# A three-layer graph convolution on one core: the matmul engine's program written out for all graphs in place of a loop

## The chip, the core and the metric

The kernel runs on one core of a Trainium2 chip. Five engines take part, each with its own program: TensorE (PE in the profile; its weight loads are listed apart as PEld), VectorE (DVE), ScalarE (ACT), GpSimd (POOL) and SyncE (SP), which issues most DMAs. They meet only at semaphores. A letter q behind an engine's name (SPq, PEq) means its sequencer, the part that reads the program and hands instructions to the engine. The metric is the device time of one execution in microseconds.

## The reference

For 16 graphs of 512 nodes with 256 features, three graph convolutions, a residual and a layer norm:

```python
def _gcn_layer(x, adj, W, b):
    support = jnp.einsum('bnf,fh->bnh', x, W)
    return jnp.einsum('bnm,bmh->bnh', adj, support) + b
x = jax.nn.relu(_gcn_layer(batch_graph, adj, W1, b1))
x = jax.nn.relu(_gcn_layer(x, adj, W2, b2))
out = _gcn_layer(x, adj, W3, b3)
# and around it:
x = _layernorm(x + _L0_gnn_ref(x, adj, ...), axis=-1)
```

Shapes: x (16, 512, 256), adj (16, 512, 512), each W (256, 256), all fp32.

## The kernel before

Every fp32 operand of a matmul is split into a coarse part and a remainder (names ending in `_hi` and `_lo`, type fp32r), and every product is made of three matmuls: hi times hi, hi times lo, lo times hi (`three_passes`, lines 320, 321 and 324). ACT writes each `_hi` out of PSUM, DVE each `_lo`. Layer 1 is computed as (adj x) W1, layers 2 and 3 as adj (h W).

TensorE's work on a graph falls into stages, here in the order of the code's `step` (line 462), which works on graph b and on the next one, b + 1, in turn:

- `aggregate(b + 1)`: adj x into the banks `acc_a`; 24 matmuls of 512 columns.
- `hidden2(b)`: layer 2's product with adj into `acc_b`; 24 of 512 columns.
- `dense1(b + 1)`: the product with W1 into `acc_c`; 12 of 512 columns. The last but one of them signals `h1_near_end` (line 323).
- `support3(b)`: h2 times W3 into `acc_a`; 24 of 256 columns. Ahead of it stand three waits: on `h1_near_end`, on `w_lo_ready` (the weights, long there) and on `h2_lo_ready`.
- `support2(b + 1)`: h1 times W2 into `acc_b`; 24 of 256 columns.
- `output(b)`: layer 3's product with adj into `acc_c`; 48 of 256 columns.

That is 156 matmuls in a step, each with its weight load. There are 14 such steps (b = 0 to 13), between a start part (graph 0's first layer, with transposes) and an end part (the rest of graphs 14 and 15). `step(r, u)` takes a round r and a place u in the round; the graph is r * 3 + u (`graph`, line 166).

Before the change, each engine runs steps 0 to 11 as a loop of four rounds (`rounds`, line 174), whose body holds three steps, u = 0, 1, 2, since three buffers of each big tile are used in turn. Steps 12 and 13 are written out behind the loop. In the loop r is a register of the engine, so the values that semaphores are waited for are worked out by register instructions in the program; in the steps written out they are constants. The order of work on each engine is the order in which its code is written. SyncE loads adjacency and x three graphs ahead.

Of the kernel before, what the change touches and what calls it, by code (L numbers as in the profile page):

```python
# [35 lines left out]
SLOTS = 3  # L36
# [8 lines left out]
ENGINE = mybir.EngineType  # L45
# [4 lines left out]
def gcn_resnorm(nc, x, adj, W1, b1, W2, b2, W3, b3, out):  # L50
    B, N, F = x.shape
# [6 lines left out]
    LOOPED = ROUNDS * SLOTS  # L58
# [9 lines left out]
    with ExitStack() as ctx:  # L68
# [97 lines left out]
        def graph(r, u):  # L166

            return r * SLOTS + u
# [5 lines left out]
        def rounds(engine):  # L174


            return nc.Fori(0, ROUNDS, engines=(engine,), hint_back_edge=True)
# [80 lines left out]
        def _(pool):  # L258
# [51 lines left out]
            for _, tiles, _ in LAST_PARTS[2:-1]:  # L310
                mine = slice(tiles.start, tiles.stop)
                nc.gpsimd.tensor_scalar(minus_mean[:, mine], mean_var[:, mine, 0], -1.0, None, ALU.mult
                                        ).then_inc(minus_ready, 1)
# [3 lines left out]
        def _(pe):  # L317
# [47 lines left out]
            def aggregate(r, u):  # L365

                s, c = u % SLOTS, graph(r, u)
                pe.wait_ge(x_lo_ready, c + 1)
                for k in range(MT):
                    aggregate_tile(s, c, k)  # L370
# [12 lines left out]
            def dense1(r, u):  # L383

                c = graph(r, u)
                for h in range(FT):
                    cols = slice(h * P, (h + 1) * P)
                    for k in range(FT):
                        if h == 0:
                            pe.wait_ge(ax_lo_ready, 2 * c + k + 1)  # L390
                        mm = three_passes(acc_c[h][:], w_hi[:, 0, k, cols], w_lo[:, 0, k, cols],
                                          axT_hi[:, k], axT_lo[:, k], k == 0, k == FT - 1,
                                          h1_near_end if h == k == FT - 1 else None)
                    mm.then_inc(h1_done, 1)
# [17 lines left out]
            def support2(r, u):  # L412

                support(acc_b, h1T_hi, h1T_lo, 1, h1_lo_ready, s2_done, graph(r, u), BY_K)

            def support3(r, u, order):

                pe.wait_ge(w_lo_ready, 3)
                support(acc_a, h2T_hi, h2T_lo, 2, h2_lo_ready, s3_done, graph(r, u), order)

            def hidden2(r, u, near_end=None):
                s, b = u % SLOTS, graph(r, u)
                pe.wait_ge(s2_lo_ready, 2 * b + 2)
                for h in range(FT):
                    cols = slice(h * P, (h + 1) * P)
                    for k in range(MT):
                        mm = three_passes(acc_b[h][:], s2_hi[:, k, cols], s2_lo[:, k, cols],
                                          adjT_hi[s][:, k], adjT_lo[s][:, k], k == 0, k == MT - 1,
                                          near_end if h == FT - 1 and k == MT - 1 else None)
                    mm.then_inc(h2_done, 1)  # L430


            def output(r, u, parts):

                s, b = u % SLOTS, graph(r, u)
                pe.wait_ge(s3_lo_ready, 2 * b + 2)
                for _, tiles, acc in parts:
                    for n in tiles:
                        cols = slice(n * P, (n + 1) * P)
                        at = (n - tiles[0]) * F  # L440
                        for k in range(MT):
                            mm = three_passes(acc[:, at:at + F], adjT_hi[s][:, k, cols], adjT_lo[s][:, k, cols],
                                              s3_hi[:, k], s3_lo[:, k], k == 0, k == MT - 1)
                    mm.then_inc(y_done, 1)
# [17 lines left out]
            def step(r, u):  # L462
                aggregate(r, u + 1)
                hidden2(r, u)
                dense1(r, u + 1)

                pe.wait_ge(h1_near_end, graph(r, u + 1) + 1)
                support3(r, u, BY_K)
                support2(r, u + 1)
                output(r, u, HALF_PARTS)  # L470
# [12 lines left out]
            turn_second(2)  # L483
            turn_second(3)
            support2(0, 0)
            with rounds(ENGINE.PE) as r:
                for u in range(SLOTS):
                    step(r, u)
            for b in range(LOOPED, B - 2):
                step(0, b)  # L490

            aggregate(0, B - 1)
# [314 lines left out]
```

## Time and profile before

| | us |
|---|---|
| median of 3 runs | 415.91 |
| the three runs | 414.12, 415.91, 416.34 |
| the profiled execution | 414.4 |
| its span, first to last instruction | 412.6 |
| PE busy in the span | 404.3 (98%) |
| DVE busy | 312.1 (76%) |
| ACT busy | 181.5 (44%) |
| POOL busy | 102.2 (25%) |
| mean granted clock of TensorE | 0.998 |

The profiled execution took 1.8 us more than its span. Busy time of PE is the union of its matmuls, and each matmul is drawn until its modelled end, which overlaps the next one's start; so what tells the pace of PE is the distance between starts, or the length of a stage, and not the length of one matmul.

### The profile page before, as it was taken

What the parts mean: (1) busy time and instruction counts of PE and PEld (TensorE: products, weight loads), DVE (VectorE), ACT (ScalarE), POOL (GpSimd) and SP (SyncE); (2) the same over time, 40 slices, a digit from 0 to 9 for tenths busy, and PEclk for the clock granted to TensorE, in tenths of its full rate; (3) what the DMA queues carried; (4) which work ended last, traced back from release to release, by engine and by line L of the source; (5) the groups of instructions that cost most, each with busy time, mean ns of one, the idle gap of its engine ahead of it and who ended that gap; (6) DMA issues with size and microseconds to landing.
All of it is one profiled execution on the core that took longest, in us unless ns stands there. A gap on an engine that the chain in (4) does not pass through costs nothing.

```text
span 412.6 us, 6977 instructions
## 1 busy us (share of the span) xinstructions
PE 404.3 (98%) x2535; PEld 359.7 (87%) x2535; DVE 312.1 (76%) x649; ACT 181.5 (44%) x301; POOL 102.2 (25%) x77
## 2 busy tenths in 40 slices
PE   8999999999999999999999999999999999999994
PEld 5789989898898989989898898989989898898984
DVE  3765978869687795978869787795978869787545
ACT  3646163361725427163361725426163361725343
POOL 3222302323112232302323122232202323124012
PEclk9999999999999999999999999999999999999999
DMA  8984062260804417061260804418053260201003
GB/s 235 215 165 74 26 143 37 92 112 29 170 4 129 75 51 153 25 147 31 91 112 25 173 5 128 76 51 153 23 129 53 94 112 30 72 2 51 2 2 102
DMA packets 137341, 35.06 MB, mean 85 GB/s; under 512 B 117104, under 2 KB 136816, under 8 KB 137328
## 3 DMA queue, kind: packets, MB, share of 16 engines
q1 hardware_dynamic: 137184, 34.74, 38.3%
q8 instruction: 9, 0.15, 0.2%
q10 hardware_dynamic: 144, 0.13, 0.1%
q14 instruction: 4, 0.03, 0.0%
HBM read 26.48 MB, written 8.39 MB: 85 GB/s over the span
## 4 chain that ended last, share of the span: by engine, by line
PE 94%; DVE 2%; DMA 2%; SPq 1%; issue 0%; POOL 0%; DVEq 0%
PE acc_b L320 11%; PE acc_b L321 11%; PE acc_b L324 11%; PE acc_c L320 10%; PE acc_c L324 10%; PE acc_c L321 10%; PE acc_a L320 5%; PE acc_a L355 5%; PE acc_a L321 5%; PE acc_a L324 5%; PE acc_a L354 5%; PE acc_a L358 5%; DMA adj_raw<-in_adj 2%; SPq L218 0%; PE turned L344 0%; DVE stats L704 0%
## 5 line engine op out<-in xcount | busy, mean ns | idle before, releaser
L263 POOL TENSOR_TENSOR x_lo<-x_rows,x_hi 128x1024 fp32r<-128x1024 f32 x15 | 36.1, 2408 | 156.7 <-DVE x_hi L664 156.7
L320 PE MATMUL acc_c<-s_hi,adjT_hi 128*128 128x256 f32 x248 | 68.9, 278 | 0.3 <-DVE s_lo L637 0.3
L324 PE MATMUL acc_c<-s_hi,adjT_lo 128*128 128x256 f32 x248 | 68.8, 277 | 0.0
L321 PE MATMUL acc_c<-s_lo,adjT_hi 128*128 128x256 f32 x248 | 68.7, 277 | 0.0
L523 ACT ACTIVATE axT_hi<-acc_a 128x512 fp32r<-128x512 f32 x32 | 19.1, 598 | 105.7 <-PE acc_a L324 104.4
L516 ACT ACTIVATE adjT_hi<-turned 128x512 fp32r<-128x512 f32 x62 | 36.8, 599 | 52.8 <-DVE turned L620 48.5
L278 POOL TENSOR_TENSOR rstd<-var_eps,minus_half 128x2 f32<-128x2 f32 x30 | 22.3, 743 | 136.1 <-DVE var_eps L692 136.1
L718 DVE TENSOR_SCALAR y<-y,mean,rstd 128x256 f32<-128x256 f32 x56 | 50.3, 939 | 4.2 <-POOL rstd L278 3.3
L321 PE MATMUL acc_b<-adjT_lo,s_hi 128*128 128x512 f32 x128 | 49.8, 389 | 0.0
L320 PE MATMUL acc_b<-adjT_hi,s_hi 128*128 128x512 f32 x128 | 49.8, 389 | 0.0
L324 PE MATMUL acc_b<-adjT_hi,s_lo 128*128 128x512 f32 x128 | 49.8, 389 | 0.0
L320 PEld LDWEIGHTS acc_c<-s_hi,adjT_hi 128*128 128x128 f32 x248 | 46.5, 188 | 0.7 <-issue 0.4
L321 PEld LDWEIGHTS acc_c<-s_lo,adjT_hi 128*128 128x128 f32 x248 | 46.6, 188 | 0.0
L324 PEld LDWEIGHTS acc_c<-s_hi,adjT_lo 128*128 128x128 f32 x248 | 46.5, 188 | 0.0
L626 DVE TENSOR_TENSOR adjT_lo<-turned,adjT_hi 128x512 fp32r<-128x512 f32 x62 | 40.1, 687 | 4.4 <-ACT adjT_hi L516 2.4
L637 DVE TENSOR_TENSOR h2T_lo<-acc_b,h2T_hi 128x512 fp32r<-128x512 f32 x32 | 22.1, 691 | 26.5 <-ACT h2T_hi L532 26.5
L270 POOL TENSOR_TENSOR x_rows<-x_rows,b_rows 128x1024 f32<-128x1024 f32 x16 | 38.3, 2397 | 1.6 <-DMA b_rows<-in_b 1.6
L637 DVE TENSOR_TENSOR h1T_lo<-acc_c,h1T_hi 128x512 fp32r<-128x512 f32 x32 | 22.1, 692 | 21.3 <-ACT h1T_hi L532 21.3
L637 DVE TENSOR_TENSOR s_lo<-acc_b,s_hi 128x512 fp32r<-128x512 f32 x32 | 22.0, 692 | 21.1 <-ACT s_hi L523 21.0
L354 PE MATMUL acc_a<-adjT_hi,x_hi 128*128 128x512 f32 x96 | 37.7, 393 | 0.0
L355 PE MATMUL acc_a<-adjT_hi,x_lo 128*128 128x512 f32 x96 | 37.6, 391 | 0.0
L320 PE MATMUL acc_a<-w_hi,h2T_hi 128*128 128x256 f32 x128 | 37.0, 289 | 0.0
(90 smaller groups left out, 975.7 us busy)
## 6 DMA issues: line engine op xcount, KB each, us to landing
adj_raw<-in_adj SPq DMA_DIRECT2D x60, 256.0 KB, 4.5
out_y<-y SPq DMA_DIRECT2D x31, 256.0 KB, 2.2
x_rows<-in_x SPq DMA_DIRECT2D x15, 512.0 KB, 3.6
adj_raw<-in_adj SPq DMA_DIRECT2D x1, 1024.0 KB, 7.8
w_raw<-in_W SPq DMA_DIRECT2D x3, 256.0 KB, 5.2
x_rows<-in_x SPq DMA_DIRECT2D x4, 128.0 KB, 4.2
b_rows<-in_b SPq DMA_DIRECT2D x1, 512.0 KB, 11.0
out_y<-y ACTq DMA_DIRECT2D x1, 128.0 KB, 2.7
```

The source lines that it names most:

```text
L263: nc.gpsimd.tensor_tensor(x_lo[:], x_rows[s][:], x_hi[:].bitcast(F32), ALU.subtract).then_inc(x_lo_ready, 1)
L270: nc.gpsimd.tensor_tensor(x_rows[s][:], x_rows[s][:], b3_rows[:], ALU.add).then_inc(x_biased, 1)
L278: nc.gpsimd.tensor_tensor(rstd[:, mine], var_eps[:, mine], minus_half[:, :len(tiles)], ALU.pow).then_inc(rstd_ready, 1)
L320: nc.tensor.matmul(acc, st_hi, mv_hi, start=start, stop=False)
L321: mm = nc.tensor.matmul(acc, st_hi, mv_lo, start=False, stop=False)
L324: return nc.tensor.matmul(acc, st_lo, mv_hi, start=False, stop=stop)
L354: nc.tensor.matmul(acc[:], hi, adjT_hi[s][:, k], start=k == 0, stop=False)
L355: nc.tensor.matmul(acc[:], lo, adjT_hi[s][:, k], start=False, stop=False)
L516: nc.scalar.activation(adjT_hi[u % SLOTS][:, k], source[:], ACT.Copy).then_inc(adjT_hi_ready, 1)
L626: nc.vector.tensor_tensor(adjT_lo[s][:, k], source[:], adjT_hi[s][:, k].bitcast(F32), ALU.subtract).then_inc(adjT_lo_ready, 1)
L637: nc.vector.tensor_tensor(lo[half], acc[half][:], hi[half].bitcast(F32), ALU.subtract).then_inc(lo_ready, 1)
L718: last = nc.vector.tensor_scalar(y[s][:, n], y[s][:, n], mean[:, n:n + 1], rstd[:, n:n + 1], ALU.subtract, ALU.mult)
```

## The change

TensorE's loop goes away. All 14 steps are written out in its program, with constants for b and for the values it waits for. The loops of the other four engines stay as they are, and so do the matmuls, their order and the buffers.

```diff
@@ -483,10 +483,7 @@
             turn_second(2)
             turn_second(3)
             support2(0, 0)
-            with rounds(ENGINE.PE) as r:
-                for u in range(SLOTS):
-                    step(r, u)
-            for b in range(LOOPED, B - 2):
+            for b in range(B - 2):
                 step(0, b)
 
             aggregate(0, B - 1)
```

PE's instructions at the seam between `dense1` and `support3`. In the loop of before, in its first step (u = 0), with the semaphores waited for in brackets:

```order
L320 MATMUL acc_c<-axT_hi,w_hi 128x512
L321 MATMUL acc_c<-axT_lo,w_hi 128x512
L324 MATMUL acc_c<-axT_hi,w_lo 128x512
L404 REGISTER_ALU [waits w_lo_ready,h1_near_end]
L320 MATMUL acc_a<-w_hi,h2T_hi 128x256 [waits h2_lo_ready]
```

The same place in the changed program, in its first step, and alike in every other:

```order
L320 MATMUL acc_c<-axT_hi,w_hi 128x512
L321 MATMUL acc_c<-axT_lo,w_hi 128x512
L324 MATMUL acc_c<-axT_hi,w_lo 128x512
L320 MATMUL acc_a<-w_hi,h2T_hi 128x256 [waits h2_lo_ready,w_lo_ready,h1_near_end]
L321 MATMUL acc_a<-w_lo,h2T_hi 128x256
```

The register instruction of line 404 is gone, and all three waits stand with the first matmul of `support3`. In the loop of before, the steps u = 1 and u = 2 and the written-out steps 12 and 13 already have the second form.

PE's instructions at the end of the loop of before (the last of `output` of step u = 2, the branch, and the first of step 12 behind the loop):

```order
L324 MATMUL acc_c<-s_hi,adjT_lo 128x256
L486 REGISTER_ALU
L486 COMPARE_AND_BRANCH
L354 MATMUL acc_a<-adjT_hi,x_hi 128x512 [waits adjT_hi_ready,x_lo_ready]
L355 MATMUL acc_a<-adjT_hi,x_lo 128x512
```

The seam between two steps in the changed program, where the loop had its branch:

```order
L321 MATMUL acc_c<-s_lo,adjT_hi 128x256
L324 MATMUL acc_c<-s_hi,adjT_lo 128x256
L354 MATMUL acc_a<-adjT_hi,x_hi 128x512 [waits adjT_hi_ready,x_lo_ready]
L355 MATMUL acc_a<-adjT_hi,x_lo 128x512
L354 MATMUL acc_a<-adjT_hi,x_hi 128x512
```

The counting and the branch are gone. The same number of matmuls is executed; the program that holds them is longer by nine steps.

## Rows read from the trace of the kernel before

**Rows 1.** The page: busy time of PE, and the chain that ended last

```profile
PE 404.3 (98%) x2535; PEld 359.7 (87%) x2535; DVE 312.1 (76%) x649; ACT 181.5 (44%) x301; POOL 102.2 (25%) x77
PE 94%; DVE 2%; DMA 2%; SPq 1%; issue 0%; POOL 0%; DVEq 0%
```

**Rows 2.** Waits of PE: line, releaser, us in total, times, longest

```profile
PE acc_a L329 <- DVE zeros L741: 1.2, 1, 1.2
PE turned L335 <- DMA adj_raw<-in_adj: 0.6, 1, 0.6
PE turned L344 <- DMA adj_raw<-in_adj: 0.5, 1, 0.5
PE acc_c L320 <- DVE s_lo L637: 0.3, 1, 0.3
```

**Rows 3.** Windows, one a step: start:end length, PE busy (matmuls), clock, DMA share, GB/s

```profile
21.15:46.25 25.10, 25.10 (x159) 1.00 0.54 96
46.25:70.86 24.61, 24.61 (x159) 1.00 0.41 86
...
95.46:120.56 25.10, 25.10 (x158) 1.00 0.40 84
120.56:145.17 24.61, 24.61 (x159) 1.00 0.40 85
...
318.40:343.01 24.61, 24.61 (x159) 1.00 0.41 87
343.01:367.62 24.61, 24.61 (x159) 1.00 0.14 43
```

**Rows 4.** Windows, PE busy with matmuls into acc_a alone, steps 3 and 4

```profile
95.46:120.56 25.10, 8.71 (x48) 1.00 0.40 84
120.56:145.17 24.61, 8.61 (x49) 1.00 0.40 85
```

**Rows 5.** The same for acc_b

```profile
95.46:120.56 25.10, 8.59 (x48) 1.00 0.40 84
120.56:145.17 24.61, 8.49 (x48) 1.00 0.40 85
```

**Rows 6.** The same for acc_c, steps 3, 4 and 12

```profile
95.46:120.56 25.10, 8.70 (x62) 1.00 0.40 84
120.56:145.17 24.61, 8.49 (x62) 1.00 0.40 85
318.40:343.01 24.61, 8.49 (x62) 1.00 0.41 87
```

**Rows 7.** Timeline of PE, step 3, from dense1 into support3: start, duration, instruction

```profile
108.86 0.39 PE L324 MATMUL acc_c<-axT_hi,w_lo 128*128 128x512 f32 x1
109.16 0.38 PE L320 MATMUL acc_a<-w_hi,h2T_hi 128*128 128x256 f32 x1
```

**Rows 8.** Timeline of PE at the same place of step 4

```profile
133.96 0.39 PE L324 MATMUL acc_c<-axT_hi,w_lo 128*128 128x512 f32 x1
134.19 0.38 PE L320 MATMUL acc_a<-w_hi,h2T_hi 128*128 128x256 f32 x1
```

**Rows 9.** Timeline of PE where the first round's branch lies, step 2 into 3

```profile
95.35 0.28 PE L324 MATMUL acc_c<-s_hi,adjT_lo 128*128 128x256 f32 x1
95.46 0.39 PE L354 MATMUL acc_a<-adjT_hi,x_hi 128*128 128x512 f32 x1
```

**Rows 10.** Instruction fetches, DMA queue 8 (packets, MB, share): the page's row

```profile
q8 instruction: 9, 0.15, 0.2%
```

**Rows 11.** The same queue from 71 to 318 us, inside the loop

```profile
q8 instruction: 1, 0.02, 0.0%
```

**Rows 12.** The same queue from 318 us to the end, behind the loop

```profile
q8 instruction: 5, 0.08, 0.4%
```

**Rows 13.** Timeline of DVE, step 3: the remainders that output reads

```profile
112.21 1.40 DVE L637 TENSOR_TENSOR s_lo<-acc_a,s_hi 128x512 fp32r<-128x512 f32 x2 [0.30 <-ACT s_hi L523]
```

**Rows 14.** Timeline of PE, step 3: the first matmul of output

```profile
114.91 0.28 PE L320 MATMUL acc_c<-s_hi,adjT_hi 128*128 128x256 f32 x1
```

## Prediction, made before the changed kernel was run

> **What bounds the kernel now.** I read the page first. PE is busy for 404.3 of 412.6 us and makes up 94% of the chain that ended last [rows 1]. The list of PE's waits comes next: four waits, 2.6 us in all (1.2 + 0.6 + 0.5 + 0.3), every one in the start part or the end part [rows 2]. In the 14 steps PE waits for no other engine. So the time of the middle is what PE's own program takes, and only two things can change it: the pace at which matmuls follow each other, and stops that the list of waits doesn't count. Busy share can't show a slower pace, since a slower pace reads as busy. I therefore cut the span at the first matmul of `aggregate` in each step, and read the length of each window [rows 3].
>
> The lengths fall into two groups. Steps 0, 3, 6 and 9, the first of each round, take 25.10 us each. The other ten take 24.60 or 24.61, among them the two that stand behind the loop. The difference is 0.49 us, four times, with nothing in between.
>
> **Where the 0.49 us lies.** I split steps 3 and 4 by the bank that the matmuls write. Step 3 is busy longer by 0.10 us in `acc_a`, 0.10 in `acc_b` and 0.21 in `acc_c` [rows 4 to 6]. What is left, about 0.07 us, lies at one seam: from the last matmul of `dense1` to the first of `support3` there are 0.30 us between starts in step 3 (108.86 to 109.16) and 0.23 in step 4 (133.96 to 134.19) [rows 7, 8]. The sum is 0.10 + 0.10 + 0.21 + 0.07 = 0.48.
>
> These pieces fit a single cause. The three stages behind the seam hold 24, 24 and 48 matmuls of 256 columns, 96 in all; 0.41 us over 96 is 4.3 ns for each, in the proportion 1 : 1 : 2 in which the extra is found. Two of those stages can be timed in rows: from the first matmul of `support3` to that of `output` step 3 takes 114.91 - 109.16 = 5.75 us for 48 matmuls [rows 7, 14], 120 ns each; the 48 of `output` take 120.56 - 114.91 = 5.65 [rows 3, 14], 118 ns each. In step 4 they take that less the 4.3 ns. So from the seam to the end of the step, PE runs at a slightly slower pace, and the 512-column matmuls of the next step put an end to it.
>
> At that seam the loop's first step holds an instruction that no other step has: the register instruction of line 404, which waits for `h1_near_end`, a signal given by the last matmul but one before the seam. I read it so: the sequencer normally works ahead of the array, but stands at this instruction until the matmuls ahead of it are nearly done. Its lead is gone, the next matmul comes 0.07 us late, and then each pair of weight load and matmul comes as fast as the sequencer gives it, 118 ns, and not as fast as the array takes it, 113 ns. The 512-column matmuls take longer to run (0.23 us from start to start, rows 8) than to issue, so they give the lead back.
>
> The Trainium skill, "Perfetto Trace Analysis", section "Sequencer-only Instruction (DRAIN, etc)", has such an instruction wait in the sequencer, which is ready for the next one only when it is done; the trace agrees with its 0.07 us and the slower pace behind it. By the opposite reading, a wait that costs only its own gap, the loop's cost would be 4 x 0.07 = 0.3 us.
>
> **The change, part by part.**
>
> Removed: the register instruction with its wait, in steps 0, 3, 6 and 9. The changed program has at this seam the form that steps 12 and 13 have, all waits with the first matmul. Step 12 uses the same buffers as steps 0, 3, 6 and 9 (places in the round count by three), has nearly the same DMA share beside it (0.41 against 0.40), and takes 24.61 us [rows 3]. So each of the four steps should fall from 25.10 to 24.61: 4 x 0.49 = 1.96, with rounding 2.0 us.
>
> Removed: the branch and its counting, four times, and the loop's entry. At the round's end between steps 2 and 3 the start-to-start distance is 0.11 us, the pace of the matmuls before it [rows 9]. The branch is covered by the work queued at PE. Gain: nothing. The remaining register instructions of the loop also stand in steps 1 and 2 of each round, which take what the written-out steps take; gain nothing.
>
> Added: nine more steps of program to fetch. Behind the loop, where the program is straight already, 5 fetches fall in 94.6 us, one in 19 us [rows 12]. Nine steps of 24.6 us, 221 us, at that rate are 12 more fetches, so queue 8 should go from 9 [rows 10] to about 20. One lasts 0.2% x 16 engines x 412.6 us / 9 = 1.5 us by the page's rounded share [rows 10]. In the loop there is only one in 247 us [rows 11]. Steps 12 and 13 run with these fetches at the full pace of 24.61 [rows 3], step 12 under the DMA load of the loop. I take the cost as zero. From below it can't be less, as a fetch hastens nothing. From above: if PE stood for a whole fetch at each of the twelve, 12 x 1.5 = 18 us. The bound is far off, and the row nearest to the case, step 12, speaks for zero.
>
> What is late next: PE comes up to 0.49 us earlier in four steps, so the others must have that much in hand. The tightest operand I find is `s_lo` for `output`: DVE ends it at 112.21 + 1.40 = 113.61, PE needs it at 114.91 [rows 13, 14], 1.3 us in hand, and after the change about 0.1 less. The other engines' loops run unchanged beside steps of 24.6 us already.
>
> The sum is -2.0 us, 0.48% of 415.9. Against the profiled execution's own 414.4 us that gives 412.4, and a span of 410.6. That execution lies below the median of the runs, 415.91, from which the sum gives 413.9. The middle of all four times is (414.4 + 415.9) / 2 = 415.2, which gives 413.2. I name 413.5, between the two.
>
> **Rivals.**
>
> *Forecast, gain of 2.0 us.* It also holds if the slow pace comes from something else that belongs to PE's loop, such as its entry and branch, since both go. 83%.
>
> *No gain: the slow steps are not made by PE's program.* The other engines branch in the same steps, 0, 3, 6 and 9, and their loops stay. Then nothing changes: 414.4 profiled, 415.2 to 415.9 as a median. Against it: PE lists no wait there [rows 2], the extra begins at one seam of PE's code and is spread as 4.3 ns a matmul, which no other engine's delay would do. 8%.
>
> *Slower: the straight program is fetched too late.* If the sequencer reaches an instruction that isn't there, PE stands. It decides from 2.0 / 12 = 0.17 us per fetch on; half a fetch at each of the twelve costs 9 us and ends at 415.2 - 2 + 9 = 422. For it: early in the run DMA load is high, a share of 0.54 in step 0 against 0.41 in step 12 [rows 3], and fetches share the engines with it. Against it: about 19 us lie between two fetches, and one lasts 1.5. 7%.
>
> *A larger gain: the loop pays for its jumps.* A fetch of 1.5 us at each of three jumps back would be 4.5 us more, ending at 409. Against it: no gap at the branch [rows 9] and one fetch in 247 us of loop [rows 11], so the body stays in place. 2%.
>
> The Trainium skill, "Runtime: NRT & Kernel Launch", section "Instruction fetch mechanics", says that a taken branch to a target outside the resident window forces a fetch and stalls the engine; the trace doesn't bear it out for this loop. By that rule the time would be the last rival's 409.
>
> **How the numbers follow.** The expected time is 413.5. The uncertainty of the median's footing is the largest term: 412.1 (414.12 - 2.0) to 414.3 (416.34 - 2.0) for the forecast alone. To hold 8 in 10 with something of the no-gain case I take 411.9 to 415.9.
>
> About 0.5% is what a measurement of this kernel can tell from no change. My 0.48% lies just short of it, so the forecast's own chance splits almost evenly: 0.41 faster by over 0.5%, 0.42 within. With the rivals (0.02 to faster, 0.08 to same, 0.07 to slower) I come to 0.43, 0.50 and 0.07.
>
> **What would show it.** In the changed profile all 14 windows from one `aggregate` to the next should be 24.6 us; the seam of step 3 should measure 0.23 us; the busy time in `acc_c` of steps 3 and 4 should be the same 8.49; queue 8 should have about 20 packets; no new wait of PE should appear. If steps 0, 3, 6 and 9 still take 25.10, the second rival holds; a gap of PE without a releaser, once in some 19 us, would be the third. Steps that are each longer than 24.61 without a gap would mean a pace that a straight program can't keep, which nothing here shows.

## The result, and the profile after

| | before | after |
|---|---|---|
| median of 11 runs, us | 414.92 | 412.89 |
| lowest and highest | 413.79, 416.34 | 411.68, 414.19 |
| profiled execution | 414.4 | 414.0 |
| its span | 412.6 | 412.2 |

The ratio of after to before is 0.9947, with a 95% interval from 0.9932 to 0.9963: 2.0 us less by the medians. Eight more runs of before had been added to the three known ahead of the prediction; they moved its median from 415.91 to 414.92.

The two profiles alone would tell another story, since their spans differ by 0.4 us only. The windows show why. These are steps of the changed kernel, cut at the first matmul of `aggregate` as in [rows 3] (start:end length, PE busy, matmuls, clock, DMA share, GB/s):

```profile
22.74:47.35 24.61, 24.61 (x158) 1.00 0.53 94
47.35:71.96 24.61, 24.61 (x159) 1.00 0.41 86
96.56:121.17 24.61, 24.61 (x158) 1.00 0.41 87
121.17:145.78 24.61, 24.61 (x159) 1.00 0.40 86
318.02:342.63 24.61, 24.61 (x158) 1.00 0.41 87
342.63:367.24 24.61, 24.61 (x159) 1.00 0.14 43
```

Step 0 (first row) and step 3 (third row) took 25.10 us before [rows 3] and now take what all others take. From the first step's start to the last one's end it is 367.24 - 22.74 = 344.50 us, where it was 367.62 - 21.15 = 346.47: 1.97 us less. The end part is the same (412.2 - 367.2 = 45.0 us, 412.6 - 367.6 = 45.0). But the first step begins at 22.74 us and not at 21.15 [rows 3]. The start part took 1.6 us longer in this one execution and hid most of the gain. Whether that belongs to the change is a question for an experiment (g1 below).

The seam of step 3 from `dense1` into `support3`, on the timeline of PE (start, duration, instruction), beside [rows 7, 8]:

```profile
109.96 0.39 PE L324 MATMUL acc_c<-axT_hi,w_lo 128*128 128x512 f32 x1
110.19 0.38 PE L320 MATMUL acc_a<-w_hi,h2T_hi 128*128 128x256 f32 x1
110.40 0.28 PE L321 MATMUL acc_a<-w_lo,h2T_hi 128*128 128x256 f32 x1
```

The distance at the seam is 0.23 us, where step 3 of before had 0.30. The busy time of matmuls into `acc_c` in steps 3 and 4, against 8.70 and 8.49 in [rows 6]:

```profile
96.56:121.17 24.61, 8.49 (x62) 1.00 0.41 87
121.17:145.78 24.61, 8.49 (x62) 1.00 0.40 86
```

Instruction fetches on queue 8 of the page, against 9 in [rows 10], and PE's waits, against [rows 2]:

```profile
q8 instruction: 20, 0.33, 0.3%
```

```profile
PE acc_a L329 <- DVE zeros L738: 1.2, 1, 1.2
PE turned L335 <- DMA adj_raw<-in_adj: 0.8, 1, 0.8
PE acc_c L320 <- DVE s_lo L634: 0.3, 1, 0.3
```

Twenty fetches, no new wait, no slow step: every sign that the prediction named is there. What it does not settle is whether the reason it gave is the right one, and the experiments were aimed at that.

### The profile page after: what moved, and what is told of

Its sections match the earlier page's. It is cut to its first block, busy times and chain, and to the rows that moved or that the text cites. A ratio compares the mean times of both kernels' runs of the same rounds, so it can differ in the third digit from the quotient of the medians.

```text
span 412.2 us, 6884 instructions
## 1 busy us (share of the span) xinstructions
PE 404.0 (98%) x2535; PEld 359.4 (87%) x2535; DVE 311.3 (76%) x649; ACT 181.5 (44%) x301; POOL 102.2 (25%) x77
## 4 chain that ended last, share of the span: by engine, by line
PE 96%; DVE 2%; DMA 1%; issue 0%; SPq 0%; POOL 0%; DVEq 0%
PE acc_b L320 11%; PE acc_b L324 11%; PE acc_b L321 11%; PE acc_c L320 10%; PE acc_c L321 10%; PE acc_c L324 10%; PE acc_a L320 5%; PE acc_a L355 5%; PE acc_a L354 5%; PE acc_a L358 5%; PE acc_a L324 5%; PE acc_a L321 5%; DMA adj_raw<-in_adj 1%; DVE stats L701 0%; PE turned L344 0%; DVE y L699 0%
```

## The experiments

The theory on record, A: the register instruction in front of `support3` holds the wait for `h1_near_end`, the sequencer loses its lead there, and the 96 matmuls of 256 columns behind it then come at the sequencer's pace of 118 ns and not at the array's 113. Against it stood the loop's entry and branch, and the loops of the other engines. As A fell in part, theories F, G, I and S followed; each is stated in the expectation of the run that tests it. "Seam" is the distance from the last matmul of `dense1` to the first of `support3`, and "pace" the distance between matmuls behind it, both from start to start. A wait is "held by the sequencer" when an instruction that only the sequencer executes carries it, and "held in PE's queue" when the matmul (in the trace, its weight load) carries it. f3, f4, g2, g3 and f5 ran once each; what is read from them are the lengths of their steps, which in each profile agree to 0.02 us over all 14.

### e1: the loop kept, the wait taken off the register instruction

```diff
+                pe.wait_ge(h2_lo_ready, 2 * graph(r, u) + 1)
                 pe.wait_ge(h1_near_end, graph(r, u + 1) + 1)
                 support3(r, u, BY_K)
```

> TensorE's loop is kept as before; one line is added, which names the wait for h2_lo_ready ahead of the one for h1_near_end. The register instruction still stands between dense1 and support3 of the first step of a round, but now holds no wait, and all three waits stand with the first matmul. Theory A (the wait on a register instruction takes the sequencer's lead): steps 0, 3, 6 and 9 fall from 25.10 to 24.61 us, the seam from 0.30 to 0.23 us, and the time is that of the written-out program, 2.0 us under before, ratio 0.995. Rival B (the loop's entry and branch make the slow steps): the four steps stay at 25.10 and the ratio is 1.000. Rival C (the other engines' loops make them): 25.10 as well.

Measured: ratio 1.0113 (1.0088 to 1.0138), slower by 4.3 us. Windows of steps 3 and 12:

```profile
96.60:121.65 25.05, 25.05 (x159) 1.00 0.39 84
322.02:347.07 25.05, 25.05 (x159) 1.00 0.39 85
```

All three expectations missed: not four steps are slow, but all 14, those behind the loop too. The waits that the traces record with each instruction tell why. In every program here the first matmul of `support3` carries one wait, on its weight load: of several named in a row the first stays there, and the others go to a semaphore instruction ahead of it; a register instruction among them, as in the looped steps u = 0, takes a wait too. So the order views ahead of the prediction, which put all three waits at the first matmul, are too coarse: in the changed program `h1_near_end` alone is there, and a semaphore instruction executed at 108.1 us in step 3, 2.1 us ahead, carries the two that have long come true. In the written-out step of before and after the first named is `h1_near_end`. In e1 it is `h2_lo_ready`, so the wait for `h1_near_end` went to a semaphore instruction. That instruction, by its line's answer (engine's sequencer, count, duration in ns min/median/max), in e1:

```profile
L404 PEldq EVENT_SEMAPHORE  x16: 51/2205/2817, 32.3 to 400.3; - x16
```

and in before, where the same line has twelve semaphore instructions and the four register instructions:

```profile
L404 PEldq EVENT_SEMAPHORE  x12: 51/51/51, 57.7 to 395.8; - x12
L404 PEldq ALU_OP  x4: 32/32/32, 34.8 to 257.7; - x4
```

In e1 the sequencer stands at it for 2.2 us by the median, where a semaphore instruction whose wait has come true takes 51 ns. So the edit removed the register instruction's wait and put a wait of the same kind into every step. That is what made the next question sharp: it is not the register instruction that matters, nor the loop, but on what the wait for `h1_near_end` sits.

### e2: a wait on a sequencer instruction in every looped step

```diff
                 pe.wait_ge(h1_near_end, graph(r, u + 1) + 1)
+                if not isinstance(r, int):
+                    pe.wait_ge(adjT_hi_ready, 3 * graph(r, u) + 2)
                 support3(r, u, BY_K)
```

> The loop of before, with a wait on a register-valued count that has long been reached put behind the one on h1_near_end in every looped step, so that a register instruction holds the wait for h1_near_end in all three steps of a round and not in the first alone. Theory A: all twelve looped steps take 25.10 us or some hundredths more, steps 12 and 13 stay at 24.61; eight more slow steps are 8 x 0.49 = 3.9 us over before, ratio 1.009. Rival B (entry and branch): only steps 0, 3, 6 and 9 are slow, the others gain at most the 0.07 us of the seam, 0.6 us in all, ratio 1.001.

Measured: ratio 1.0025 (1.0006 to 1.0043). Windows of steps 3, 4 and 7:

```profile
96.15:121.04 24.89, 24.78 (x158) 1.00 0.40 84
121.04:145.84 24.80, 24.78 (x159) 1.00 0.39 85
195.52:220.76 25.24, 25.18 (x158) 1.00 0.39 83
```

Here the sequencer is held too, and PE stands still for longer: from start to start at the seam 0.41 us in step 4 and 0.50 in step 3. Behind it the pace is the fast one, in 11 of 12 looped steps: `support2` and `output` take 2.72 and 5.44 us as in a fast step of before, and the cost is the standstill alone (24.80 - 24.61 = 0.19). In step 7 alone the slow pace came, and 25.24 us. Theory A can't give this: a sequencer without a lead would set the slow pace every time.

The sequencer's own instructions in before say the same. The first register instruction behind `output` of step 3, a slow step, by its line in that window:

```profile
L368 PEldq ALU_OP  x1: 32/32/32, 118.5 to 118.5; - x1
```

The last matmul of `output`, which stands ahead of it in the program, starts on PE's timeline at:

```profile
120.44 0.28 PE L324 MATMUL acc_c<-s_hi,adjT_lo 128*128 128x256 f32 x1
```

So the sequencer is 1.9 us ahead of the array there, 16 matmuls, and in step 4 it is as far ahead (143.2 against 145.06). In the slow stretch it regained its lead, and the array was slow all the same. The slow pace is the array's, not the sequencer's.

### e3: no wait for h1_near_end at all

The changed kernel, with `pe.wait_ge(h1_near_end, ...)` left out of `step`.

> The changed kernel without the wait for h1_near_end ahead of support3 in the 14 steps (the end part keeps its own). No step has a wait that blocks the sequencer. Theory A: nothing to regain but the first matmul of support3, which is followed by the next after 0.21 us where the others take 0.11; if that 0.10 belongs to the wait, steps fall to 24.51 and the time by 1.4 us against the changed kernel, ratio to before 0.991; if it belongs to the change of shape from 512 to 256 columns, steps stay at 24.61 and the ratio is 0.995. It could also lose, if the wait keeps weight loads from being drawn ahead of matmuls that they disturb: then steps are over 24.61.

Measured: ratio 1.0066 (1.0049 to 1.0083). The median of 417.25 us is 4.8 over that of e4, which has the changed kernel's steps and ran beside it (412.45); 14 x 0.34 is 4.8. Two windows, and the seam on the timeline:

```profile
96.26:121.21 24.95, 24.95 (x159) 1.00 0.41 85
121.21:146.15 24.94, 24.94 (x158) 1.00 0.40 85
```

```profile
109.67 0.39 PE L324 MATMUL acc_c<-axT_hi,w_lo 128*128 128x512 f32 x1
109.89 0.28 PE L320 MATMUL acc_a<-w_hi,h2T_hi 128*128 128x256 f32 x1
110.01 0.28 PE L321 MATMUL acc_a<-w_lo,h2T_hi 128*128 128x256 f32 x1
```

Nothing holds PE, the seam is the shortest of all here (0.22 us, and 0.12 to the next), and the step is 0.34 us longer: 0.10 us gained at the first matmul, and 0.43 lost over the other 95. The wait for `h1_near_end` pays for itself. Nor does the sequencer lack a lead here. Its last instruction ahead of `support3`, with a wait long come true, is executed at 107.6 us, 2.3 us before the first of the 96 matmuls that then come at 118 ns:

```profile
L404 PEldq EVENT_SEMAPHORE  x1: 51/51/51, 107.6 to 107.6; - x1
```

Of the expectation the losing case came true, by its size and not by the reason given.

### e4: all five engines written out

The four other loops become `for b in range(LOOPED): step(0, b, ...)`.

> All five engines' loops are written out for all graphs, TensorE's too. Theory A with covered engines: steps stay at 24.61 us, the time is that of the changed kernel, ratio to before 0.995, and only the fetched program grows. Rival C (the other engines' loops cost something behind PE): it would gain on the changed kernel, ratio under 0.993. Rival D (more program to fetch beside the loads costs time): steps over 24.61 or gaps of PE without a releaser, ratio over 0.997.

Measured: ratio 0.9957 (0.994 to 0.9973), steps of 24.61 us, 20 fetches on queue 8 and 10 on queue 14, where after has 4. The interval overlaps the changed kernel's. The loops of the other engines cost nothing behind PE, and their added fetches cost nothing either. Rivals C and D are out, D by the steps of 24.61 us rather than by the interval, which just reaches its 0.997.

### f1: written out, but held by the sequencer

```diff
+                pe.wait_ge(w_lo_ready, 3)
                 pe.wait_ge(h1_near_end, graph(r, u + 1) + 1)
                 support3(r, u, BY_K)
```

> The changed kernel, written out for all graphs, with the wait for w_lo_ready (long satisfied) named first at the seam ahead of support3. That alone moves the wait for h1_near_end from the first matmul to a semaphore instruction ahead of it, which the sequencer executes. Theory F (what holds the first matmul of 256 columns decides the pace behind it: held by its own wait in PE's queue, 113 ns a matmul; held by a sequencer instruction, 118 ns): all 14 steps take 25.05 us, 14 x 0.44 = 6.2 us over the changed kernel, ratio to before 1.010, although no loop is left. Rival L (the loop is to blame, and writing out cures it): steps stay at 24.61, ratio 0.995.

Measured: ratio 1.0099 (1.0067 to 1.0131). The windows of steps 3 and 4, and the seam:

```profile
96.37:121.42 25.05, 25.05 (x159) 1.00 0.40 85
121.42:146.46 25.04, 25.04 (x158) 1.00 0.39 84
```

```profile
109.77 0.39 PE L324 MATMUL acc_c<-axT_hi,w_lo 128*128 128x512 f32 x1
110.04 0.36 PE L320 MATMUL acc_a<-w_hi,h2T_hi 128*128 128x256 f32 x1
110.23 0.28 PE L321 MATMUL acc_a<-w_lo,h2T_hi 128*128 128x256 f32 x1
```

As theory F expected, to the hundredth. A redundant line, on a condition long true, turns the faster kernel into a slower one without a loop: 418.68 us by the median, against 412.89 for the changed kernel and 412.52 for f2, which ran beside f1 and has the fast steps. The second difference, 6.2, is 14 x 0.44. Writing out is not what cures. One thing stays odd: five of the six executions took 418.4 to 418.8 us, and one took 414.13. It was not the profiled one, so what its steps took can't be said.

### f2: the loop kept, the wait on the matmul

```diff
+                if u == 0 and not isinstance(r, int):
+                    pe.wait_ge(s2_lo_ready, 2 * graph(r, u) + 1)
                 hidden2(r, u)
```

> TensorE's loop is kept. A wait that is already satisfied, with the same register value that h2_lo_ready needs, is named ahead of hidden2 in the first step of a round; the value is then in a register when the seam comes, no register instruction is needed there, and the wait for h1_near_end stands with the first matmul of support3, as in the written-out steps. Theory F: all 14 steps take 24.61 us and the time is that of the changed kernel, ratio 0.995, loop and all. Rival L: steps 0, 3, 6 and 9 stay at 25.10, ratio 1.000.

Measured: ratio 0.9978 (0.9959 to 0.9997). The windows of steps 3 and 4 with the loop kept:

```profile
96.58:121.18 24.60, 24.60 (x158) 1.00 0.41 85
121.18:145.79 24.61, 24.61 (x158) 1.00 0.39 85
```

The steps are those of the changed kernel, all 14 of them. So the whole gain in the steps is to be had with one more wait in the loop, on a condition already true. The ratio is smaller than 0.995, while the median of 412.52 us is the changed kernel's; before ran faster in this comparison, at 413.66. By the steps f2 and the changed kernel are the same, and by the ratios that isn't shown.

### f3: held on the matmul, but freed early

```diff
-                                      h1_near_end if h == k == FT - 1 else None)
+                                      h1_near_end if h == FT - 1 and k == 0 else None)
```

> The changed kernel with h1_near_end signalled three matmuls (0.68 us) earlier, so the first matmul of support3 is still held by its own wait in PE's queue, but freed long before its turn. Theory F in its plain form: pace 113 ns, steps of 24.61 us or a little less. Theory G (the first weight load must be held so late that it can't be drawn ahead of the last matmuls of dense1, which shows as 0.21 us between the first two matmuls of support3; only then is the pace 113 ns): the first two follow each other at 0.12 us, all others at 118 ns, and steps take 24.94 us as without the wait.

Measured: 417.23 us, steps of 24.94 us, seam of 0.23 us and 0.12 to the next matmul, then 118 ns. The first weight load of `support3`, held in the changed kernel until just before its matmul, starts here 0.22 us ahead of it (109.37), as in e3:

```profile
109.15 0.19 PEld L320 LDWEIGHTS acc_a<-w_hi,h2T_hi 128*128 128x128 f32 x1
```

Theory F in its plain form falls, and G's figures come true: a wait on the matmul that ends before its turn is as good as none.

### f4: the hold moved to the start of output

`support2` signals from its last but one matmul, and the first matmul of `output` waits for that; nothing holds `support3`.

> The changed kernel with the hold moved: none ahead of support3, and one ahead of output, whose first matmul waits in PE's queue for a signal of the last but one matmul of support2. Theory G: support3 and support2 run at 118 ns (2.82 and 2.83 us), output at 113 ns after a first distance of 0.21 us (5.44 + 0.10 us); a step takes 24.61 + 0.11 + 0.10 - 0.10 = 24.8 us at most. Rival S (the pace is set only where 512 columns change to 256): output takes 5.66 us and the step 24.94.

Measured: 421.8 us, steps of 25.15 us. Busy time into `acc_c` in one step, and the seam of `output`:

```profile
98.44:123.60 25.16, 8.81 (x62) 1.00 0.40 85
```

```profile
117.84 0.39 PE L321 MATMUL acc_c<-s_hi,adjT_hi 128*128 128x256 f32 x1
118.06 0.28 PE L322 MATMUL acc_c<-s_lo,adjT_hi 128*128 128x256 f32 x1
118.18 0.28 PE L325 MATMUL acc_c<-s_hi,adjT_lo 128*128 128x256 f32 x1
```

(The lines are shifted by one.) The hold acts, with 0.22 us between the first two, and costs 0.10 us ahead of and behind the first matmul, 24.95 + 0.20 = 25.15. It doesn't bring the fast pace. G is out. Rival S had the slow pace right and left out those 0.20 us. The hold helps where 512 columns change to 256, and at the one place tried between matmuls of 256 it doesn't.

### g1: the changed kernel once more

> The changed kernel once more, unaltered. By every theory all 14 steps take 24.61 us. What it is for is the start part: the first aggregate of the steps began at 22.74 us in the profile after and at 21.15 in the one before. If the later start belongs to the change, it is at 22.7 again and the spans of the runs spread little; if it varies from run to run, the profiles scatter between 21 and 23 us and the single spans by some 2.5 us, as the runs of before do. Ratio to before 0.995.

Measured: 412.47 us against 414.61, ratio 0.995 (0.9933 to 0.9967). The steps take 24.62 us, and the first begins at 23.43. The other eight executions have spans of 410.5 to 412.6 us, and before's fourteen 412.1 to 414.7. Over all kernels here the first step began between 20.91 (f3) and 23.43 us (g1), and f2, with the loop, had it at 22.76. So the 1.6 us of the two profiles are a scatter that each execution draws anew. The late start is the array's clock. In g1 the granted clock of the start part is 0.93 of 2.4 GHz by the mean, and in f5, which began at 20.98, it is 1.00:

```profile
0.00:23.43 23.43, 20.26 (x99) 15.42 (x100) 11.41 (x21) 10.38 (x17) 7.70 (x13) 0.93 0.86 212
```

```profile
0.00:20.98 20.98, 18.85 (x100) 14.05 (x100) 11.41 (x21) 10.47 (x17) 6.07 (x12) 1.00 0.89 223
```

The Trainium skill, "TensorE: Matmul & The Clock Gate", section "What's actually happening", calls the ramp at a kernel's start variable from run to run; the spread of the starts agrees with it.

The clock column doesn't show all of it. In g1 it falls to 0.50, the level of 1.2 GHz, from 8.1 us on, after PE had stood for 1.9 us waiting for a load, and matmuls of 512 columns stand 0.42 us apart there (PE alone; then the timeline):

```profile
8.20:11.40 3.20, 3.20 (x11) 0.50 1.02 304
```

```profile
10.61 0.63 PE L355 MATMUL acc_a<-adjT_hi,x_lo 128*128 128x512 f32 x1
11.03 0.62 PE L354 MATMUL acc_a<-adjT_hi,x_hi 128*128 128x512 f32 x1
```

In the profile after the column reads 1.00 through the whole start part, and yet these matmuls stand 0.42 us apart for a while, nearly twice the 0.23 us that they take otherwise:

```profile
7.33 0.63 PE L355 MATMUL acc_a<-adjT_hi,x_lo 128*128 128x512 f32 x1
7.75 0.63 PE L354 MATMUL acc_a<-adjT_hi,x_hi 128*128 128x512 f32 x1
...
10.63 0.39 PE L354 MATMUL acc_a<-adjT_hi,x_hi 128*128 128x512 f32 x1
10.86 0.40 PE L355 MATMUL acc_a<-adjT_hi,x_lo 128*128 128x512 f32 x1
```

The trace of after holds no record of the clock before 9.97 us (that of before begins at 4.82), and where there is no record the column reads 1.00. By the spacing, the array was at the lower level there too. The same spacing of 0.42 us is found in the start parts of five profiles, after, f2, f4, g1 and g3, and these are the five whose first step begins late, at 22.74 to 23.43 us; the other nine have it nowhere between 4 and 20 us and begin at 20.91 to 21.67. TensorE's loop is not what tells them apart: f2 has it and after does not among the late ones, before has it and f5 does not among the others. What makes the clock come late in one execution and not in another isn't shown.

### g2: a sequencer-held wait ahead of dense1

A signal from `hidden2`'s last but one matmul, waited for by a semaphore instruction ahead of `dense1`; the rest as in the changed kernel.

> The changed kernel with one more sequencer-held wait, ahead of dense1, whose matmuls have 512 columns: a semaphore instruction waits for a signal of the last but one matmul of hidden2. Theory S (only the change from 512 to 256 columns sets the pace): the wait costs its own standstill, 0.04 to 0.07 us as at the other seam, stages behind it keep 2.72, 2.82, 2.72 and 5.44 us, and steps take 24.65 to 24.68. Rival (a sequencer-held wait slows whatever follows it until the sequencer's lead is back): more than 0.1 us a step, over 24.7.

Measured: steps of 24.76 us (24.77 at most). The seam costs 0.04 us, the second matmul of `dense1` comes 0.31 us after the first, and the others stand 0.225 to 0.236 us apart, not 0.227; `dense1` takes 2.84 us, not 2.72. The stages behind it keep 2.82, 2.72 and 5.44. The size is the rival's (over 0.1 us a step) and not what theory S gave. So ahead of 512 columns too a sequencer-held wait costs more than its gap, though less than ahead of 256 (0.15 against 0.44 us).

### g3 and f5: held until dense1 has ended

Both wait for `h1_done` in place of `h1_near_end`; in g3 `w_lo_ready` is named first as in f1, so the sequencer holds, and in f5 the matmul does.

> As f1 (the sequencer holds ahead of support3), but until the last matmul of dense1 has ended and not the last but one, so PE stands still for longer: 0.45 to 0.55 us from start to start at the seam in place of 0.27. The twelve looped steps of e2 had 0.41 to 0.50 us there, and all but one of them were fast behind it. Theory I (a long enough standstill gives the fast pace whoever holds): 113 ns behind the seam, steps of 24.61 + 0.25 = 24.9 us. Rival (a sequencer-held first matmul always gives the slow pace, and e2's extra register work made the difference): 118 ns, steps of 25.3 us.

> The changed kernel, first matmul of support3 held by its own wait in PE's queue, but until the last matmul of dense1 has ended. Theory F: fast pace behind it, 113 ns; the standstill grows by about 0.2 to 0.25 us, steps take 24.8 to 24.9 us. If it is slow (25.2 us and more), holding in the queue is not what gives the fast pace, but the moment at which the hold ends.

Measured: g3 424.04 us, a step of 25.30:

```profile
99.12:124.42 25.30, 25.20 (x159) 1.00 0.39 84
```

f5 415.51 us, a step of 24.83:

```profile
95.48:120.31 24.83, 24.77 (x158) 1.00 0.40 86
```

g3 has 0.50 us at the seam (112.53 to 113.03) and is slow behind it, as the rival of its expectation said; f5 has 0.44 (108.88 to 109.32) and is fast, as theory F said. Theory I is out: the length of the standstill alone doesn't decide. Of e2, whose seams lie at 0.41 to 0.50 us as well, it can only be said that register and semaphore instructions stood between the held one and the matmul; why these gave the fast pace 11 times in 12 stays open.

## What the runs say together

All distances are from start to start on PE, in step 3 or 4:

| kernel | first matmul of support3 held by | seam, us | to the next, us | pace behind, ns | step, us |
|---|---|---|---|---|---|
| before, steps 0, 3, 6, 9 | register instruction | 0.30 | 0.22 | 118 | 25.10 |
| e1, f1 | semaphore instruction | 0.27 | 0.19 | 118 | 25.05 |
| g3 | semaphore instruction, until `dense1` ended | 0.50 | 0.19 | 118 | 25.30 |
| e2 | register instruction, others behind | 0.41, 0.50 | 0.19, 0.22 | 113 (11 of 12) | 24.80, 24.89 |
| before's others, after, f2 | its own wait | 0.23 | 0.21 | 113 | 24.61 |
| f5 | its own wait, until `dense1` ended | 0.44 | 0.22 | 113 | 24.83 |
| f3 | its own wait, freed early | 0.23 | 0.12 | 118 | 24.94 |
| e3 | nothing | 0.22 | 0.12 | 118 | 24.95 |

Matmuls of 256 columns have two paces on this array, 113 and 118 ns, in the same program with the same operands. Which one it is gets set at the change from 512 to 256 columns and holds for the next 96 matmuls. Held on the matmul itself until near its turn, the run behind is fast; with no hold, or with one in the sequencer just ahead of the matmul, it is slow. That much the runs show, with e2 as the exception: there the sequencer holds and the run is fast 11 times in 12. What the array does differently at the two paces isn't shown: a weight load starts 3 to 4 ns after the matmul before it at either.

One more candidate can be put aside by the traces, the moment at which the first weight load of `support3` starts. In step 3 of before (slow) and of the changed kernel (fast) it starts alike, 0.01 us ahead of its matmul (109.16 and 110.19); what differs is what ended its wait, which stands in the brackets:

```profile
109.15 0.19 PEld L320 LDWEIGHTS acc_a<-w_hi,h2T_hi 128*128 128x128 f32 x1 [0.32 <-issue]
```

```profile
110.18 0.19 PEld L320 LDWEIGHTS acc_a<-w_hi,h2T_hi 128*128 128x128 f32 x1 [0.25 <-PE acc_c L321]
```

And it starts 0.03 us ahead both in f1 (slow) and in step 4 of e2 (fast).

## Why the prediction was right, and where it was wrong

**PE alone bounds the middle, and only its pace or its stops count.** Right. e4 wrote out the other engines for nothing.

**Four steps of 25.10 us fall to 24.61, 2.0 us in all.** Right: 1.97 us by the windows, 2.03 by the medians, ratio 0.9947. The median of 412.89 lies in the range, 0.6 us under the 413.5 named. That difference is the footing: before's median settled at 414.92, and 414.9 - 2.0 is 412.9. A median of three runs was 1.0 us off, half of the effect in question. The gain came out at 0.53%, a hair over the bound that the prediction put it a hair short of; the chances for the two sides, 0.43 and 0.50, said no more than that.

**The cause lies at the seam ahead of support3, in the wait on the register instruction.** Right as to the place, and shown by f2, which changes little but that and has all steps at 24.61 with the loop. Too narrow as to the thing: a semaphore instruction with that wait does the same (e1, f1), and so does no wait (e3).

**"Its lead is gone ... and then each pair of weight load and matmul comes as fast as the sequencer gives it, 118 ns."** Wrong. This is the step that failed. The sequencer is 1.9 us ahead at the end of a slow step; e3, in which nothing holds it and it enters the 118 ns stretch 2.3 us ahead, is slow; e2, in which it is held in twelve steps, is fast in eleven. The array has the slower pace of its own. The number did not hang on this step: it came out right because the changed program has the same form at the seam as step 12, and step 12 had been measured in the same trace. The proportion of 1 : 1 : 2 over 96 matmuls, which was read as proof of one cause, was right about there being one and silent on which. What sets the pace is, as far as is known, whether the first matmul's own wait holds it until near its turn; why the array then keeps 113 ns, and why e2 does so too, stays open.

**The rule on waits in the sequencer.** The Trainium skill, "Perfetto Trace Analysis", section "Sequencer-only Instruction (DRAIN, etc)", has such an instruction wait inside the sequencer; the semaphore instruction's 2.2 us in e1 agrees. The step that the prediction hung on it, that the lost lead sets the pace, did not hold.

**Branch, entry and other register instructions cost nothing.** Right: f2 has them all and 24.60 to 24.61 us in each step. A stall at each jump back, as by the rule of "Runtime: NRT & Kernel Launch" of the Trainium skill, section "Instruction fetch mechanics", doesn't show in this loop. The rule is for a branch target that isn't resident; with a fetch at each of three jumps f2 would, by the prediction's estimate of 1.5 us a fetch, be some 4.5 us longer than the changed kernel, and its loop shows one fetch, as before's did [rows 11].

**Twelve more fetches cost nothing.** Right: 11 more came, 20 in all, and no step shows them. None of the three rivals, no gain, late fetches or a larger gain, came true.

**The start part was not in the sum.** The prediction treated it as fixed. It scatters by 2.5 us between executions, more than the whole gain, and in the profile after it hid all but 0.4 us of it: the profiled execution took 414.0 us, where the prediction had 412.4 for it.

## What to carry to other kernels

A loop's cost can be where the compiler puts a wait. When several waits meet in front of one instruction, look in the built program at which of them the engine's own instruction carries and which ones go to instructions that the sequencer executes, since the order in which they are named decides it and about 6 us of 413 hung on one redundant line here (f1). Cut a span into its repeated steps before comparing profiles: the steps told 25.10 from 24.61 to a hundredth, while the spans of single executions scatter by more than the gain. And a step elsewhere in the same trace that already has the new form is a better price than a mechanism, which may be wrong while the number is right.

## What the runs showed of the hardware that was not expected

- Two paces of 256-column fp32r matmuls, 113 and 118 ns from start to start, set at the entry from 512 columns and kept for 96 matmuls in every profile here. Holding the first matmul back, which costs 0.10 us, makes the rest faster by 0.43 us (e3 against after).
- The same hold between two stages of 256 columns brought nothing but its cost of 0.20 us (f4).
- The clock of the array reached its full level later in some executions than in others, which moved the first step by up to 2.5 us, and the granted clock on record begins only 4 to 10 us into the span; the spacing of the matmuls shows the level where the record is missing (g1).
- A sequencer-held wait ahead of 512-column matmuls unsettles their spacing (225 to 236 ns around 227) and costs 0.15 us, four times its gap (g2).
- One execution of f1 in six took 4.5 us less than the others, about what 14 steps of 24.61 us in place of 25.05 would give (14 x 0.44 = 6.2) less a late start. No trace of it exists, so this is a guess.
